# A transformer tower's token stage in 9 tiles of 128 tokens instead of 11 of 108, with calls ordered anew

## The diff under test

The token stage (first norm, token matmul, second norm, turning, residual) works on 9 tiles of 128 tokens. A group's 108 tokens then lie in one or two tiles; the residual is written to `h0` by tile and copied by DMA, on chip, to the groups' rows in `z`. The column means are taken by a matmul of the scaled gain (`gs1`) with the raw weights, and gain and means are applied in one VectorE operation per 128 rows of weights. The weights come in two transfers, in an order laid out by the host. The experts' hidden layer takes two batches, groups 0 to 7 and 8 to 10. The call lists of all engines, and of the transfers, are ordered anew. All operations of the token stage lose their `0:tokens(g)` and take 128 rows in the same manner as the functions shown. The core of the diff:

```diff
+NT = NTOK // 128
...
-HB = ((0, 4), (4, 8), (8, NG))
+HB = ((0, 8), (8, NG))
...
+def pieces(g):
+
+    a, e, out = g * GI * TOK, g * GI * TOK + tokens(g), []
+    while a < e:
+        n = min(e, (a // 128 + 1) * 128) - a
+        out.append((a // 128, a % 128, a - g * GI * TOK, n))
+        a += n
+    return out
+
+
+def last_tile(g):
+    return pieces(g)[-1][0]
...
+        h0 = sb("h0", [128, NT, D])
...
         def hp(b, ni):
-            return ps[:, b % 2, 0:2 * ni * NP].rearrange("p (e i s) -> p e i s", e=2, i=ni)
+            return ps[:, 0, 0:2 * ni * NP].rearrange("p (e i s) -> p e i s", e=2, i=ni)
...
-            pool.memset(share[:, :], 1.0 / PD).then_inc(share_set, 1)
...
+            def load_norm1():
+                sp.dma_start(gb1[:, :, :].rearrange("p t k -> p (t k)"), ln1_gb).then_inc(ln1_in, 16)
+
+            def load_token_weights(i):
+                k0 = i * KC // 2
+                sp.dma_start(wt[:, k0:k0 + KC // 2, :].rearrange("p k e -> p (k e)"),
+                             w_tok[:, k0 * D:(k0 + KC // 2) * D]).then_inc(wtok_in[i], 16)
+
+            def load_turned(t):
+                o = t * 128 * KC
+                sp.dma_start(xT[:, o:o + KC * 128], x_t[:, o:o + KC * 128]).then_inc(xT_in[t], 16)
+
+            def load_x(t):
+                if t >= NB:
+                    sp.wait_ge(st1_ready, t - NB + 1)
+                sp.dma_start(xs[:, t % NB, :], x[t * 128:t * 128 + 128, :]).then_inc(x_in[t], 16)
...
+            def regroup(g):
+                sp.wait_ge(r_ready, last_tile(g) + 1)
+                for t, p, q, n in pieces(g):
+                    sp.dma_start(z[q:q + n, g, :], h0[p:p + n, t, 0:D]).then_inc(h0_in[g], 16)
...
+            load_norm1(); load_token_weights(0); load_token_weights(1); load_turned(0); load_x(0)
+            load_ident(); load_norm2(); load_imgsel(); load_turned(1); load_turned(2); load_x(1)
+            load_qkv(); load_x(2); load_turned(3); load_turned(4); load_x(3); load_turned(5)
+            load_attention(); load_x(4); load_x(5); load_turned(6); load_x(6); load_rows()
+            load_turned(7); load_turned(8); load_x(7); load_slots(); regroup(0); regroup(1); load_x(8)
+            regroup(2); load_experts(); regroup(3); regroup(4); regroup(5); regroup(6); regroup(7)
+            regroup(8); regroup(9); regroup(10); store(0); store(1); store(2); store(3); store(4)
+            store(5); store(6); store(7); store(8); store(9); store(10)
...
+            def column_means():
+                pe.wait_ge(gs1_ready, 1)
+                for kc in range(KC):
+                    if kc % (KC // 2) == 0:
+                        pe.wait_ge(wtok_in[kc // (KC // 2)], 16)
+                    mm = pe.matmul(csp(), gs1[:, kc:kc + 1].broadcast_to([128, 128]), wt[:, kc, :],
+                                   start=kc == 0, stop=kc == KC - 1)
+                mm.then_inc(csp_ready, 1)
...
-            def column_means():
-                pe.wait_ge(share_set, 1)
...
-                    pe.wait_ge(wg_ready, kc + 1)
-                    mm = pe.matmul(csp(), share[:, :], wg[:, kc, :], start=kc == 0, stop=kc == KC - 1)
-                mm.then_inc(csp_ready, 1)
...
+            def token(t):
+                o = t * 128 * KC
+                pe.wait_ge(xT_in[t], 16)
+                if t >= 2:
+                    pe.wait_ge(y1_ready, t - 1)
...
-                    mm = pe.matmul(tokp(g), xT[:, o + kc * n:o + (kc + 1) * n], wc[:, kc, :],
+                    if t == 0:
+                        pe.wait_ge(wc_ready, kc + 1)
+                    mm = pe.matmul(tokp(t), xT[:, o + kc * 128:o + (kc + 1) * 128], wc[:, kc, :],
                                    start=kc == 0, stop=kc == KC - 1)
...
-                pe.wait_ge(hT_ready, g + 1)
+                pe.wait_ge(hT_ready, last_tile(g) + 1)
...
-                if b == 1:
-                    pe.wait_ge(v_ready, NG)
-                if b >= 2:
-                    pe.wait_ge(hb_ready, b - 1)
+                if b >= 1:
+                    pe.wait_ge(hb_ready, b)
...
-            column_means(); offset(); token(0); token(1); token(2); turn_h(0); token(3); qk(0)
-            values(0); turn_h(1); token(4); norms(0); qk(1); gram(0); token(5); turn_h(2); token(6)
...
+            column_means(); offset(); token(0); token(1); turn_h(0); token(2); qk(0); values(0)
+            norms(0); token(3); gram(0); turn_h(1); token(4); qk(1); values(1); turn_h(2); norms(1)
...
+            def mean_shares():
+                dve.wait_ge(ln1_in, 16)
+                dve.tensor_scalar(gs1[:, :], gb1[:, 0, :], 1.0 / PD, None, ALU.mult).then_inc(gs1_ready, 1)
...
             def token_weights():
-                dve.wait_ge(ln1_in, 32)
-                dve.wait_ge(wtok_in, 16)
+                dve.wait_ge(csp_ready, 1)
                 for kc in range(KC):
-                    dve.tensor_scalar(wg[:, kc, :], wt[:, kc, :], g1[:, kc:kc + 1], None,
-                                      ALU.mult).then_inc(wg_ready, 1)
-                dve.wait_ge(wg_ready, KC)
-                dve.wait_ge(csp_ready, 1)
-                dve.tensor_tensor(wc[:, :, :], wg[:, :, :], csp().unsqueeze(1).broadcast_to([128, KC, D]),
-                                  ALU.subtract).then_inc(wc_ready, 1)
+                    dve.scalar_tensor_tensor(wc[:, kc, :], wt[:, kc, :], gb1[:, 0, kc:kc + 1], csp(),
+                                             ALU.mult, ALU.subtract).then_inc(wc_ready, 1)
+
+            def token_offset():
                 dve.wait_ge(bwp_ready, 1)
                 dve.tensor_copy(bw[:, :], bwp()).then_inc(bw_ready, 1)
...
+            def ln2_norm(t):
+                dve.wait_ge(rstd2_ready, t + 1)
+                dve.tensor_scalar(h0[:, t, :], y1[:, t % NB, :], mv2[:, t, 0:1], rstd2[:, t:t + 1],
+                                  ALU.subtract, ALU.mult).then_inc(n_ready, 1)
...
-                dve.wait_ge(r_ready, g + 1)
+                dve.wait_ge(h0_in[g], 16 * len(pieces(g)))
                 dve.tensor_tensor(z[0:n, g, :], prp(g), z[0:n, g, :], ALU.add).then_inc(z_ready, 1)
...
+            def keep_h_offset(t):
+                pool.wait_ge(rmul_ready, t + 1)
...
-                pool.tensor_tensor(z[0:n, g, :], z[0:n, g, :], b2row[0:n, :], ALU.add).then_inc(r_ready, 1)
+                pool.tensor_tensor(h0[:, t, :], h0[:, t, :], b2row[:, :], ALU.add).then_inc(r_ready, 1)
...
-    arrays["in_x_t"] = np.concatenate(
-        [patches[g * GI * TOK:g * GI * TOK + tokens(g)].reshape(tokens(g), KC, 128).transpose(2, 1, 0)
-         .reshape(128, KC * tokens(g)) for g in range(NG)], axis=1)
-    arrays["in_w_tok"] = w["tok_W_proj"]
-    arrays["in_ln1_g"] = w["tok_ln1_g"].reshape(KC, 128).T
-    arrays["in_ln1_b"] = w["tok_ln1_b"].reshape(KC, 128).T
+    arrays["in_x_t"] = (patches.reshape(NT, 128, KC, 128).transpose(3, 0, 2, 1).reshape(128, NT * KC * 128))
+    arrays["in_w_tok"] = w["tok_W_proj"].reshape(KC, 128, D).transpose(1, 0, 2).reshape(128, KC * D)
+    arrays["in_ln1_gb"] = np.stack([w["tok_ln1_g"], w["tok_ln1_b"]]).reshape(2 * KC, 128).T
...
```

More of the change, by code:

```diff
@@ L53, in tokens, with build @@
     return images(g) * TOK
-def build(nc, x, x_t, w_tok, ln1_g, ln1_b, ln2_g, ln2_b, g2col, b2col, w_qk, w_v, w_proj, b_proj, temp, slots, scale,
+def pieces(g):
[7 more added lines that the diff above has]
+    return pieces(g)[-1][0]
+def build(nc, x, x_t, w_tok, ln1_gb, ln2_g, ln2_b, g2col, b2col, w_qk, w_v, w_proj, b_proj, temp, slots, scale,
           w_down, b_down, w_up, b_up, ident_h, imgsel_h, negmask_h, out):
@@ L170, in bwp, with tokp, htp @@
             return ps[:, 1, 0:D]
[L172 to L176, removed]
+        def tokp(t):
+            return ps[:, 6 + t % 2, 0:D]
+        def htp(t):
+            return ps[0:F, 5, 0:256].rearrange("p (f n) -> p f n", f=2)
         def qkp(g):
@@ L227, in yop @@
             return ps[0:tokens(g), (4, 1)[g % 2], 0:D]
-        x_in = [sem(f"x_in{g}") for g in range(NG)]
-        xT_in = [sem(f"xT_in{g}") for g in range(NG)]
+        x_in = [sem(f"x_in{t}") for t in range(NT)]
+        xT_in = [sem(f"xT_in{t}") for t in range(NT)]
+        h0_in = [sem(f"h0_in{g}") for g in range(NG)]
         ident_in = sem("ident_in")
         ln1_in = sem("ln1_in")
-        wtok_in = sem("wtok_in")
+        wtok_in = [sem(f"wtok_in{i}") for i in range(2)]
         ln2_in = sem("ln2_in")
@@ L335, in _ @@
         def _(sp):
[L336 to L345, removed]
@@ L362, in _ @@
[L362 to L368, removed]
@@ new lines, in load_ident, with load_norm2, load_imgsel, load_qkv @@
+            def load_ident():
+                sp.dma_start(ident[:, :], ident_h).then_inc(ident_in, 16)
+            def load_norm2():
+                sp.dma_start(g2[:, :], g2col).then_inc(ln2_in, 16)
+                sp.dma_start(b2[:, :], b2col).then_inc(ln2_in, 16)
+            def load_imgsel():
+                sp.dma_start(imgsel[:, :], imgsel_h).then_inc(imgsel_in, 16)
+            def load_qkv():
```

(139 more changed lines are left out.)

309 lines of the change are left out of this document (94 added, 215 removed).

## What the kernel has to compute

```python
p = _layernorm(p, ln1_g, ln1_b)                    # 1152 x 768
y = einsum('bnd,de->bne', p, W_proj)               # 768 -> 192
h = _layernorm(y, ln2_g, ln2_b)
# attention, 8 heads of 24 channels
q, k, v = split(h @ W_qkv)
q = q / norm(q, axis=1); k = k / norm(k, axis=1)   # over the 36 tokens
attn = softmax(einsum('bnhd,bnhe->bhde', q, k) * temp)
a = einsum('bhde,bnhe->bnhd', attn, v) @ W_proj + b_proj
h = _layernorm(h + a)
# soft mixture of experts, 32 slots of an image
Xn = l2_normalize(h); logits = Xn . (l2_normalize(slot_params) * scale)
D = softmax(logits, over tokens); C = softmax(logits, over slots)
H = gelu(einsum('bnpd,ndh->bnph', Xn^T D, W_down) + b_down)
Y = (H W_up + b_up) combined with C
out = _layernorm(h + Y)
```

## Baseline

| what | value |
|---|---|
| time, median of 3 runs | 133.83 us |
| profiled execution: its time, its span | 132.76 us, 131.0 us |
| TensorE matmuls (PE) busy | 113.6 us, 87% |
| TensorE weight loads (PEld) busy | 92.6 us, 71% |
| VectorE (DVE) busy | 86.9 us, 66% |
| ScalarE (ACT) busy | 71.9 us, 55% |
| GpSimd (POOL) busy | 66.4 us, 51% |
| chain that ended last | PE 68%, ACT 10%, DVE 7%, issue 5% |
| mean granted TensorE clock | 0.968 |
| bytes read, written in device memory | 9.17 MB, 0.88 MB |

### Profiler output for the unedited kernel

How to read it: one execution, slowest core, us unless ns; L and a number is a source line. 1 busy time by engine, 2 the same in 40 slices (tenths; PEclk the granted TensorE clock), 3 DMA queues, 4 the chain that set the end, 5 groups by cost and what they waited for, 6 DMA issues and landing times.

```text
span 131.0 us, 4847 instructions
## 1 busy us (share of the span) xinstructions
PE 113.6 (87%) x1779; PEld 92.6 (71%) x1779; DVE 86.9 (66%) x380; ACT 71.9 (55%) x236; POOL 66.4 (51%) x158
## 2 busy tenths in 40 slices
PE   0099999799999999999999999999995988899930
PEld 0099996769787689768787776989773776677610
DVE  0126883929758386737992796899998344488870
ACT  3000023435467661467758856957779768836672
POOL 8600366636667186998953293555423300215780
PEclk9999999999999999999999999999999596899997
DMA  2999998795410000000000000000000000000223
GB/s 11 334 313 285 276 324 315 305 316 165 125 46 8 0 8 0 5 0 5 3 5 5 0 5 5 0 10 0 5 0 5 0 3 0 0 5 25 72 71 104
DMA packets 7678, 10.35 MB, mean 79 GB/s; under 512 B 2056, under 2 KB 5032, under 8 KB 7656
## 3 DMA queue, kind: packets, MB, share of 16 engines
q1 hardware_dynamic: 7656, 10.06, 25.0%
HBM read 9.17 MB, written 0.88 MB: 77 GB/s over the span
## 4 chain that ended last, share of the span: by engine, by line
PE 68%; ACT 10%; DVE 7%; issue 5%; POOL 4%; DMA 3%; SPq 1%; POOLq 1%; DVEq 0%; ACTq 0%
PE ps L410 11%; PE ps L434 11%; PE ps L480 7%; PE ps L581 5%; ACT hb L1043 5%; PE ps L502 5%; PE ps L493 4%; DMA wt<-in_w_tok 3%; PE ps L465 3%; PE ps L398 3%; PE ps L525 3%; PE ps L452 2%; PE ps L548 2%; ACT L1043 2%; PE ps L421 2%
## 5 line engine op out<-in xcount | busy, mean ns | idle before, releaser
L410 PE MATMUL ps<-wc,xT 128*108 128x192 f32 (+1 forms) x132 | 23.2, 328 | 0.1
L410 PEld LDWEIGHTS ps<-wc,xT 128*108 128x108 f32 (+1 forms) x132 | 20.8, 170 | 0.9 <-issue 0.4
L947 ACT ACTIVATE hT<-ps,b,g 96x108 f32<-96x108 f32 (+1 forms) x22 | 8.3, 431 | 20.8 <-PE ps L421 20.8
L434 PE MATMUL ps<-wqk,hT 96*108 96x384 f32 (+1 forms) x44 | 16.5, 497 | 0.0
L971 ACT ACTIVATE km<-ps,imgsel 108x192 f32<-108x192 f32 (+1 forms) x32 | 11.1, 417 | 6.1 <-PE ps L434 6.1
L581 PE MATMUL ps<-wu,hb 128*96 128x192 f32 (+1 forms) x44 | 11.0, 385 | 2.0 <-ACT hb L1043 2.0
L480 PE MATMUL ps<-hT,wv 96*128 96x108 f32 (+1 forms) x88 | 12.0, 279 | 0.0
L480 PEld LDWEIGHTS ps<-hT,wv 96*128 96x128 f32 x88 | 10.9, 191 | 0.7
L641 DVE BATCH_NORM_STATS2 st<-xs 108x6 f32<-108x384 f32 (+1 forms) x22 | 10.9, 537 | 0.0
L1166 POOL TENSOR_SCALAR var<-mv 108x1 f32<-108x1 f32 (+1 forms) x11 | 2.5, 223 | 15.9 <-DVE mv L873 15.8
L1094 POOL TENSOR_SCALAR var<-mv 108x1 f32<-108x1 f32 (+1 forms) x11 | 2.4, 222 | 14.5 <-DVE mv L647 14.0
(11 more groups left out here) (107 smaller groups left out, 302.3 us busy)
## 6 DMA issues: line engine op xcount, KB each, us to landing
xT<-in_x_t SPq DMA_DIRECT2D x10, 324.0 KB, 7.7
xs<-in_x SPq DMA_DIRECT2D x10, 324.0 KB
out<-o SPq DMA_DIRECT2D x10, 81.0 KB
wt<-in_w_tok SPq DMA_DIRECT2D x1, 576.0 KB, 4.2
wqk<-in_w_qk SPq DMA_DIRECT2D x1, 288.0 KB, 8.2
xT<-in_x_t SPq DMA_DIRECT2D x1, 216.0 KB, 6.8
xs<-in_x SPq DMA_DIRECT2D x1, 216.0 KB
wv<-in_w_v SPq DMA_DIRECT2D x1, 192.0 KB, 8.6
```

The lines of the kernel that those rows point to most:

```text
L410: mm = pe.matmul(tokp(g), xT[:, o + kc * n:o + (kc + 1) * n], wc[:, kc, :], start=kc == 0, stop=kc == KC - 1)
L434: mm = pe.matmul(qkp(g), hT[:, f, t0:t0 + tokens(g)], wqk[:, f, :, :, :].rearrange("p j h d -> p (j h d)"), start=f == 0, stop=f == 1)
L947: ins = act.activation(hT[:, f, t0:t0 + tokens(g)], htp(g)[:, f, :], ACT.Identity, bias=b2[:, f:f + 1], scale=g2[:, f:f + 1])
```

## Expected

TensorE was taken to bound the kernel. Savings of 3.9 (token matmuls), 2.5 (opening) and 1.0 us (gelu batches) from 133.8 us gave 126.4; 0.8 us back for copies made 127.2 us, range 123.0 to 131.5 us.

## On the chip

The kernel now needs 3.9% less time.

The kernel after takes 128.34 us (median of 4 runs, 127.38 to 128.69), the one before 133.52 us in the same comparison (132.72 to 134.02): a ratio of 0.961, 95% interval 0.953 to 0.968. The two profiled executions lie closer together, 132.76 and 128.69 us.

The account below looks back on a forecast made before the run.

Parts of the forecast that it names:

- the opening: Column means and weight forming before the first token matmul: starting on raw weights, without waits for scaled ones, saves 2.5 us.
- TensorE as the bound: From 30 to 50 us TensorE is busy 20.00 of 20.00 us, so work removed there comes straight off the end.
- 3.9 us for two tiles less: Token matmuls: nine tiles instead of eleven, each 1.95 us whether 108 or 128 tokens, remove 3.9 us.
- The gelu batches: Experts' hidden layer: an earlier batch goes, its slots come in one wider batch, perhaps 1 us remains as gain.
- 0.8 us for the on-chip copies of the residual: Residual waits for a transfer and the next group's mix for the residual: 0.8 us taken back from the gain.
- The way to the slower side: Copies land later than the order assumes, TensorE stands about 1 us per group: about 137 us; slower by over 1%: 0.07.
- the first term: Token matmuls on TensorE: nine tiles instead of eleven, 3.9 us saved.

## Afterwards

### Why the time fell by 5.2 us, and where the prediction was right and wrong

The main cause: nine token tiles of 128 rows in place of eleven of 108 take 24 matmul instructions, 3.9 us of busy time, from a TensorE that has next to no slack. The token matmuls went from 23.2 to 19.3 us. With 24 such instructions put back into the kernel after, it took 131.75 us in place of 128.34 us, so about 3.4 us of the 5.2 us are shown to be theirs. Of the remainder, the two profiled executions show 1.0 us as the opening's; no run shows that alone.

The prediction was 127.2 us, in a range of 123.0 to 131.5; measured were 128.34 us. Point by point:

- TensorE as the bound, and 3.9 us for two tiles less, a tile of 128 costing what one of 108 does: right. The instructions kept their spacing of 0.163 us, and 3.4 of 3.9 us arrived at the end.
- The opening: this step failed. The prediction had it that the column means (a matmul of the scaled weights, ahead of the first token matmul) took 3.85 us "because each step waits for a scaled weight", and counted 2.5 us. The trace of the kernel before speaks against it: its six scalings ran from 5.99 to 7.46 us, about 0.25 us each, while the two matmul instructions of one step took 0.64 us, so after the first step the wait cost nothing. In the kernel after no weights are scaled first, and the means still took 4.2 us. With matmuls of a constant tile put ahead, which wait for nothing, the means of the kernel after took 2.0 us and those of the kernel before 1.95 us. What was slow was TensorE's start: its first instructions go at half rate, 0.32 us apart in place of 0.16, until about 10 us in both profiled executions. The clock column shows 1.00 there, but the spacing is that of the lower of the two levels, 1.2 in place of 2.4 GHz; at a granted clock of 0.50, at 106.28 us in the kernel after, instructions of 192 columns were 0.32 us apart as well. The Trainium skill, TensorE: Matmul & The Clock Gate, Part 1, says that the array's default state is throttled and activity releases it; the trace agrees (0.32 against 0.16 us). The change started TensorE 2.0 us earlier and spent 1.0 us of it at half rate; the first token matmul came 1.0 us earlier (12.10 to 11.07 us). This size is that of one pair of executions, for the higher rate doesn't come at a fixed time: with the new opening the first token matmul came at 10.15 to 11.50 us in the five traces of it at full granted clock, with the old one at 12.10 and 12.97 us.
- The gelu batches: "perhaps 1 us" for one batch less had the wrong mechanism. A number of batches has no price by itself. Two batches alone, in the old order, made the kernel before 3.7 us slower (137.18 us); three batches in the new order made the kernel after about 4 us slower (132.72 us, ratio to before 0.994). In both, the clock's shortfall around the first gelu round (the share of the clock that wasn't granted, times the time) grew from 3.4 to 6.8 us, and TensorE's idle time grew (from 17.4 to 20.2 us, and from 17.3 to 18.6 us). In the change, batches and order moved together, and the shortfall stayed 3.4 us.
- 0.8 us for the on-chip copies of the residual: no such cost is seen. The two whose landing the trace shows took 1.9 and 2.2 us, every group's last copy was issued 4 us or more before its residual, and VectorE never stood before the residual for one of them.
- The way to the slower side, copies that land late, didn't come.
- Not in the prediction at all: TensorE stands more often in the new order. After its first matmul it stood 12.9 us in place of 10.9; in 30 to 90 us it was 1.64 in place of 0.19 us. Which of batches, order and tiles does this wasn't separated.

In sum, 6.6 us were counted: 3.9, 2.5 and 1.0 less 0.8. The two profiled executions differ by 4.1 us in span: 3.9 us for the token matmuls and 1.0 us for the opening are gone, and everything else together took 0.8 us back. The medians differ by 5.2 us; the 1.1 us between the two figures are no more than the spread of each kernel's executions (1.3 us). So the first term was right by its mechanism, and that the total came within 1.1 us of the measured 128.34 us is in part luck: the opening gave 1.5 us less than its term in this pair and the batches not the 1.0 us counted, while the 0.8 us for the copies was counted for a wait that didn't come. What the opening is worth by itself stays open: alone in the kernel before it gave 130.7 to 136.8 us in eight executions.

### What to carry to other kernels

On a full TensorE, rows added to a tile whose instructions keep their spacing are free (0.163 us with 108 and with 128 rows here), so count instructions and fill the 128 rows. An added dependent copy cost nothing here, where it had 4 us or more to land. Before a slow first stage is put down to a wait, compare the spacing of the same instruction later on: where it is twice as long, matmuls of a constant tile in the idle time ahead can take it away. Five of them, in time, took 2.0 us off the kernel after; twelve in the kernel before ran about 1.4 us past the wait that they were to fill, and gave times from 132.87 to 149.10 us. The number of batches and the place of their calls are one decision: change one alone, and the other has to be fitted again.

### What the runs showed of the hardware

- TensorE starts slowly, though the clock column shows 1.00: 4 to 6 instructions in a microsecond, then 8. How long this lasts differs between executions: with matmuls from 1.03 us on, the higher rate was there by 4.2 us in the kernel after, and in the kernel before only at about 7 us; without them it came at about 10 us in the two profiled executions, whether TensorE began at 6.46 or at 4.44 us, and by 8.2 us in one with three batches, where TensorE began at 4.32 us.
- Standing near the gelu rounds is followed by half clock: in the kernel after TensorE was busy 1.20 of 4 us in 100 to 104 us, and the next 4 us ran at a granted clock of 0.50. The table load ahead of the gelus took 1.28 us in each kernel. The Trainium skill, ScalarE: Activation LUTs, What ACT_TABLE_LOAD costs, gives 1.283 us for it; the trace agrees.
- With the new opening alone, one execution had its transfers at 219 to 250 GB/s in 14 to 26 us, TensorE busy 2.07 of 4 us in 22 to 26 us, and then a granted clock of 0.64.
